# Eleven tiles of 384 grouped tokens in place of nine of 512

**Profile.** One profiled execution on the slowest core, in us unless ns is written; L12 is line 12 of the kernel. 1 busy time (PEld: TensorE's weight loads), 2 busy tenths in 40 slices (PEclk: granted clock), 3 DMA queues, 4 the chain that ended last, 5 costly groups with the idle time before them and its releaser, 6 DMA issues.

```text
span 1838.2 us, 27976 instructions
## 1 busy us (share of the span) xinstructions
PE 1665.6 (91%) x9395; PEld 1066.6 (58%) x9395; DVE 1271.1 (69%) x2776; ACT 977.7 (53%) x1720; POOL 665.8 (36%) x656
## 2 busy tenths in 40 slices
PE   5875899998998989899899999999999989999997
PEld 2443444433697744454348875444336779888886
DVE  7863777774363766676635476776745987999995
ACT  2322476767455357676564515766575434545451
POOL 4432122215455343333245522232143461333333
PEclk9998799999999978899889999999889999999999
DMA  7721332331001213223210113333312445455552
GB/s 244 249 85 54 102 111 88 101 116 53 19 1 43 75 53 110 82 65 97 82 40 12 38 54 90 107 91 92 117 52 90 125 137 160 126 148 139 151 139 26
DMA packets 103710, 172.94 MB, mean 94 GB/s; under 512 B 13771, under 2 KB 58755, under 8 KB 103279
## 3 DMA queue, kind: packets, MB, share of 16 engines
q1 hardware_dynamic: 96848, 161.42, 28.8%
q0 software_dynamic: 6720, 9.74, 2.8%
HBM read 119.08 MB, written 51.53 MB: 93 GB/s over the span
## 4 chain that ended last, share of the span: by engine, by line
PE 55%; DVE 18%; ACT 8%; issue 7%; DMA 5%; POOL 4%; SPq 2%; DVEq 0%; ACTq 0%; POOLq 0%
PE ps L2153 17%; PE ps L2238 8%; PE ps L2206 8%; PE ps L2192 7%; PE ps L2316 6%; PE ps L2174 5%; ACT Pr L2000 3%; DMA heads_t<-stage 3%; DVE G L1755 2%; DVE X L1475 2%; PE ps L2292 1%; DVE negmax L1398 1%; DVE G L1757 1%; ACT HQ L1975 1%; DVE GT L1324 1%
## 5 line engine op out<-in xcount | busy, mean ns | idle before, releaser
L1398 DVE TENSOR_REDUCE negmax<-ps 128x1 f32<-128x512 f32 x768 | 488.1, 680 | 231.5 <-PE ps L2174 228.3
L2000 ACT ACTIVATE Pr<-ps 128x512 f32<-128x512 f32 x768 | 410.7, 602 | 213.1 <-PE ps L2192 212.9
L2013 ACT ACTIVATE g<-ps,b1col 128x512 f32<-128x512 f32 x189 | 129.9, 688 | 279.6 <-PE ps L2153 250.6
L2192 PE MATMUL ps<-QK 55*128 55x512 f32 x768 | 241.0, 517 | 35.2 <-ACT Pr L2000 24.4
L2238 PE MATMUL ps<-W2a,G 128*128 128x288 f32 x1548 | 235.5, 302 | 9.4 <-DVE rowt L1413 5.4
L2238 PEld LDWEIGHTS ps<-W2a,G 128*128 128x128 f32 x1548 | 220.3, 191 | 23.6 <-DVE G L1757 13.0
L2206 PE MATMUL ps<-Pr,V 128*32 128x512 f32 x1536 | 223.2, 655 | 0.0
L2174 PE MATMUL ps<-QK 54*128 54x512 f32 x768 | 197.4, 448 | 22.4 <-DMA QK<-HQ 9.0
L2192 PEld LDWEIGHTS ps<-QK 55*128 55x128 f32 x768 | 92.9, 193 | 200.8 <-ACT Pr L2000 105.2
L2153 PE MATMUL ps<-HQ,W1a 128*128 128x512 f32 (+1 forms) x693 | 184.6, 406 | 7.5 <-ACT g L2013 7.5
L1755 DVE CAST G<-g 128x512 fp32r<-128x512 f32 x183 | 103.6, 566 | 98.1 <-ACT g L2013 96.6
(11 more groups left out here) (291 smaller groups left out, 2480.5 us busy)
## 6 DMA issues: line engine op xcount, KB each, us to landing
QK<-heads_t SPq DMA_DIRECT2D x192, 144.0 KB
heads_t<-stage SPq DMA_DIRECT2D x96, 252.0 KB
raw<-in_w SPq DMA_DIRECT2D x30, 576.0 KB
raw<-in_w SPq DMA_DIRECT2D x34, 432.0 KB
QK<-heads_t SPq DMA_DIRECT2D x192, 72.0 KB
tok_rows<-blank SPq DMA_DIRECT2D x4, 2700.0 KB, 20.6
XG<-tok_rows SPq DMA_DIRECT2D x9, 720.0 KB, 4.3
WA<-in_ada_w SPq DMA_DIRECT2D x3, 1728.0 KB
```

The costliest lines, as they stand in the source:

```text
L1398: dve.tensor_reduce(negmax[:, m % 2, h, t:t + 1], ps[:, row_bank(l, s, i), :], AX, ALU.max, negate=True).then_inc(a_free, 1)
L2000: act.activation(Pr[:, t % 2, 2 * half + pair, :], ps[:, (16 * s + u) % 3, :], ACT.Exp, scale=SCALE).then_inc(b_free, 1)
L2013: act.activation(g32[:, n % 2, :], ps[:, hidden_bank(l, s), :], ACT.Gelu if l == 1 else ACT.Gelu_apprx_tanh, bias=b1col[:, v % 4 if l == L ...
L2192: mm(ps[:, k % 3, :], QK[r:r + QROW + 1, g, 1, pair, 128 * t:128 * t + 128], QK[r:r + QROW + 1, g, 0, pair, :], start=True, stop=True).the ...
```

**Starting point.**

| | us |
|---|---|
| median of 3 runs (1831.49 to 1842.0) | 1838.39 |
| the profiled execution's time | 1839.96 |
| its span | 1838.2 |
| TensorE busy in the span | 1665.6 (91%) |
| VectorE busy | 1271.1 (69%) |
| ScalarE busy | 977.7 (53%) |
| GpSimd busy | 665.8 (36%) |

**Computes.**

```python
xn = _modulate(_ln(x), sh_mlp, sc_mlp)
xf = xn.reshape(-1, C)                                   # 2048 tokens x 288
topk_logits, topk_idx = jax.lax.top_k(xf @ w_gate, 2)
gates = jax.nn.softmax(topk_logits, axis=-1)
cw = jnp.sum(jax.nn.one_hot(topk_idx, 4, dtype=xf.dtype) * gates[..., None], axis=1)
hmid = jax.nn.gelu(jnp.einsum('tc,ech->eth', xf, w1) + b1[:, None, :], approximate=True)   # 1152 hidden
eo = jnp.einsum('eth,ehc->etc', hmid, w2) + b2[:, None, :]
moe = jnp.einsum('te,etc->tc', cw, eo).reshape(B, N, C)
return x + g_mlp[:, None, :] * moe
```

**Change tried.** The grouped tokens are cut into tiles of 384 (`TN`, three times 128) in place of 512, and there are eleven of them in place of nine. The table of experts, the transfers, the transposes, the hidden values, the gelu, `G`, the products, the results and the indirect adds of these tiles are by three token tiles of 128; the four windows of the first sequence, and the other layers, keep 512. In the last tile one token tile is multiplied along the way and two after it, where it was two and two. The diff, without the parts that only rename a count:

```diff
@@ -41,7 +41,9 @@
 
 
 LAST, SEL = LAYERS - 1, B - 1
-GROUPED = 2 * SEL + EXPERTS[-1] - 1
+TG = 3
+TN = 128 * TG
+GROUPED = (2 * SEL * N + EXPERTS[-1] * (TN - 1)) // TN
 
 
 FRONT = EXPERTS[-1]
@@ -221,6 +223,11 @@
     return out
 
 
+def acc(U):
+
+    return TT * min(U, WBASE[LAST] + FRONT) + TG * max(U - WBASE[LAST] - FRONT, 0)
+
+
 def tile_of(v):
 
     return v - FRONT if FRONT <= v < FRONT + GROUPED else None
@@ -264,7 +271,7 @@
     if 0 <= i < GROUPED - 1:
         out += [(1, "xg", l, i + 1, 0), (14, "ext", l, i + 1, 0)] + [(11 + 2 * c, "lng", l, i + 1, c) for c in range(3)]
     if i >= 0:
-        out += [(6 + 2 * t, "gsum", l, i, t) for t in range(TT)]
+        out += [(6 + 2 * t, "gsum", l, i, t) for t in range(TG)]
     if v == WINDOWS[l] - 1:
         out += [(21, "fin", l, v, 0), (21, "yadd", l, i, 0)]
     return out
@@ -522,10 +529,10 @@
         filled = rest("filled", [128, 4])
         before = rest("before", [128, 4])
         jump = rest("jump", [128, 4])
-        tidx = rest("tidx", [128, 8])
-        ind = rest("ind", [128, 3, 8])
-        where = rest("where", [128, 2, 8])
-        tab = rest("tab", [128, 2, 8], U32)
+        tidx = at(o_squares + 736, "tidx", [128, GROUPED - 1])
+        ind = at(o_squares + 608, "ind", [128, 3, GROUPED - 1])
+        where = rest("where", [128, 2, GROUPED - 1])
+        tab = rest("tab", [128, 2, GROUPED - 1], U32)
         pidu = rest("pidu", [128, TT], U32)
         pidx = rest("pidx", [128, TT])
         assert start + here[0] <= nc.sbuf_usable_end, here[0]
@@ -766,6 +773,10 @@
 
         FINAL = FT * (WBASE[LAYERS] - 1)
 
+        def wide_of(n):
+
+            return N if n < FT * (WBASE[LAST] + FRONT) else TN
+
         def g_at(n):
             return GL[:, n - FINAL - 3] if n >= FINAL + 3 else G[:, n % 3]
 
@@ -977,8 +988,8 @@
                 row = 0
                 if v > 0:
                     sp.wait_ge(table_ready, 1)
-                    row = sp.value_load(tab[0:1, 1, v - 1:v], min_val=0, max_val=XROWS - N)
-                sp.dma_start(XG[v % 2][:, :, :], tok_rows[bass.ds(row, N), :].rearrange("(t p) c -> p t c", p=128)).then_inc(xg_in[v % 2], 16)
+                    row = sp.value_load(tab[0:1, 1, v - 1:v], min_val=0, max_val=XROWS - TN)
+                sp.dma_start(XG[v % 2][:, 0:TG, :], tok_rows[bass.ds(row, TN), :].rearrange("(t p) c -> p t c", p=128)).then_inc(xg_in[v % 2], 16)
 
             def first_rows(b):
 
@@ -1152,7 +1163,8 @@
                     else:
                         hi, lo, rows = parts(target(kind, l, i), k)
                         hi = hi if k < 2 else hi[32:64]
-                    pool.tensor_tensor(lo, act32[rows, h % 2, :], hi.bitcast(F32), ALU.subtract).then_inc(low_done, 1)
+                    n = TN if kind == "lng" else N
+                    pool.tensor_tensor(lo[:, 0:n], act32[rows, h % 2, 0:n], hi[:, 0:n].bitcast(F32), ALU.subtract).then_inc(low_done, 1)
                     pool.wait_ge(low_done, h + 1)
                 elif kind == "out":
                     n = STEPS * l + i
@@ -1223,11 +1235,11 @@
                         pool.wait_ge(init_out, 16 * (B - 1))
                         pool.wait_ge(out_done, 16)
                     pool.wait_ge(ext_ready, i + 1)
-                    for t in range(TT):
-                        pool.wait_ge(res_ready, TT * i + t + 1)
+                    for t in range(TG):
+                        pool.wait_ge(res_ready, TG * i + t + 1)
                         pool.indirect_dma_start(out_rows, bass.IndirectOffsetOnAxis(ids[:, i % 2, t:t + 1], 0),
                                                 res[i % 2][:, t, :], None, compute_op=ALU.add).then_inc(ys_out, 16)
-                    pool.wait_ge(ys_out, 16 * TT * (i + 1))
+                    pool.wait_ge(ys_out, 16 * TG * (i + 1))
                 elif kind == "gexp":
 
                     pool.wait_ge(logits, i + 1)
@@ -1407,21 +1419,21 @@
                 if U > 0:
                     dve.wait_ge(fin_done, min(U, WBASE[LAST]))
                 if l == LAST and v == WINDOWS[l] - 1:
-                    dve.wait_ge(ys_out, 16 * TT * (GROUPED - 2))
-                for t in range(TT):
-                    dve.wait_ge(acc_full, TT * U + t + 1)
+                    dve.wait_ge(ys_out, 16 * TG * (GROUPED - 2))
+                for t in range(TT if l < LAST or v < FRONT else TG):
+                    dve.wait_ge(acc_full, acc(U) + t + 1)
                     dve.tensor_tensor(rowt[:, t, :], ps[:, t, 0:C], b2_at(l, v), ALU.add).then_inc(acc_free, 1)
                     if l == LAST and v == WINDOWS[l] - 1:
-                        dve.wait_ge(acc_free, TT * U + t + 1)
+                        dve.wait_ge(acc_free, acc(U) + t + 1)
                         dve.tensor_tensor(res[(v - FRONT) % 2][:, t, :], rowt[:, t, :], gsum[:, t, :], ALU.mult).then_inc(res_ready, 1)
                 if l == LAST and v == WINDOWS[l] - 1:
                     return
                 if l == LAST and v >= FRONT:
                     i = v - FRONT
                     if i >= 2:
-                        dve.wait_ge(ys_out, 16 * TT * (i - 1))
-                    for t in range(TT):
-                        dve.wait_ge(acc_free, TT * U + t + 1)
+                        dve.wait_ge(ys_out, 16 * TG * (i - 1))
+                    for t in range(TG):
+                        dve.wait_ge(acc_free, acc(U) + t + 1)
                         dve.tensor_tensor(res[i % 2][:, t, :], rowt[:, t, :], gsum[:, t, :], ALU.mult).then_inc(res_ready, 1)
                     return
                 if l < LAST:
@@ -1443,22 +1455,22 @@
 
             def extras(l, i):
 
-                side = XG[i % 2][:, :, CW:PAY]
+                side = XG[i % 2][:, 0:TG, CW:PAY]
                 dve.wait_ge(xg_in[i % 2], 16 * (i // 2 + 1))
                 if i >= 2:
-                    dve.wait_ge(ys_out, 16 * TT * (i - 1))
-                dve.tensor_copy(ids[:, i % 2, :], side[:, :, 7]).then_inc(dve_done, 1)
+                    dve.wait_ge(ys_out, 16 * TG * (i - 1))
+                dve.tensor_copy(ids[:, i % 2, 0:TG], side[:, :, 7]).then_inc(dve_done, 1)
                 step()
                 weight = side[:, :, 0]
                 if i > 0:
                     dve.tensor_scalar(mine[:, :], tidx[:, 0:4], where[:, 0, i - 1:i], 1.0, ALU.subtract, ALU.is_equal).then_inc(dve_done, 1)
                     dve.wait_ge(dve_done, step())
-                    dve.tensor_tensor(seen[:, 0], side[:, :, 0:4], bc3(mine[:, :], TT), ALU.mult).then_inc(dve_done, 1)
+                    dve.tensor_tensor(seen[:, 0, 0:TG], side[:, :, 0:4], bc3(mine[:, :], TG), ALU.mult).then_inc(dve_done, 1)
                     dve.wait_ge(dve_done, step())
-                    dve.tensor_reduce(cwt[:, :], seen[:, 0], AX, ALU.add).then_inc(dve_done, 1)
+                    dve.tensor_reduce(cwt[:, 0:TG], seen[:, 0, 0:TG], AX, ALU.add).then_inc(dve_done, 1)
                     dve.wait_ge(dve_done, step())
-                    weight = cwt[:, :]
-                dve.tensor_tensor(wgt[:, i % 2], side[:, :, 4:7], weight.unsqueeze(2).broadcast_to([128, TT, SEL]),
+                    weight = cwt[:, 0:TG]
+                dve.tensor_tensor(wgt[:, i % 2, 0:TG], side[:, :, 4:7], weight.unsqueeze(2).broadcast_to([128, TG, SEL]),
                                   ALU.mult).then_inc(dve_done, 1)
                 dve.wait_ge(dve_done, step())
                 dve.sem_inc(ext_ready, 1)
@@ -1519,11 +1531,11 @@
 
             def table():
 
-                dve.wait_ge(setup_done, 16)
+                dve.wait_ge(setup_done, 7 + GROUPED)
                 dve.tensor_scalar(filled[:, :], tot[:, :], 0.0, None, ALU.is_gt).then_inc(dve_done, 1)
                 dve.wait_ge(dve_done, step())
-                for k in range(1, SEL):
-                    dve.scalar_tensor_tensor(out=filled[:, :], in0=tot[:, :], scalar=float(N * k), in1=filled[:, :],
+                for k in range(1, REGION // TN):
+                    dve.scalar_tensor_tensor(out=filled[:, :], in0=tot[:, :], scalar=float(TN * k), in1=filled[:, :],
                                              op0=ALU.is_gt, op1=ALU.add).then_inc(dve_done, 1)
                     dve.wait_ge(dve_done, step())
 
@@ -1534,12 +1546,12 @@
                 for e in range(1, 4):
                     dve.tensor_tensor(before[:, e:e + 1], before[:, e - 1:e], filled[:, e - 1:e], ALU.add).then_inc(dve_done, 1)
                     dve.wait_ge(dve_done, step())
-                dve.tensor_scalar(jump[:, :], filled[:, :], -float(N), float(REGION), ALU.mult, ALU.add).then_inc(dve_done, 1)
+                dve.tensor_scalar(jump[:, :], filled[:, :], -float(TN), float(REGION), ALU.mult, ALU.add).then_inc(dve_done, 1)
                 step()
                 for e in range(3):
                     dve.tensor_scalar(ind[:, e, :], tidx[:, :], before[:, e + 1:e + 2], None, ALU.is_ge).then_inc(dve_done, 1)
                     step()
```

(47 more changed lines are left out.)

**After the run.** New time over old: 1.0064, so slower.

| | before | after |
|---|---|---|
| median, us (16 runs each) | 1834.16 (1826.7 to 1845.25) | 1845.1 (1839.52 to 1857.25) |
| ratio to before, 95% interval | | 1.0064 [1.0046, 1.0082] |
| profiled execution, us | 1839.96 | 1857.25 |
| its span, us | 1838.2 | 1855.3 |
| first tile's row numbers, `ids` (start of the grouped stage), us | 1540.6 | 1546.3 |

The kernel became slower by 0.64%, 10.9 us between the medians. The profiled execution after is the slowest of its sixteen runs. Of the 17.1 us between the two spans, 5.7 us arise before the first grouped tile, where nothing was changed but small things (in the profiled executions of the experiments, with either tile, the stage begins anywhere from 1526.7 to 1535.8 us, so this start moves from run to run); the stage itself, from the first tile's ids to the end, grew from 297.6 to 309.0 us.

The account below looks back on a forecast made before the run. VectorE was taken to become the limit at about 25.2 us a tile: ten intervals (252 us) plus an end of 41 us make 293 against 297 us, about 4 us less, so 1834 us, between 1822 and 1848 us.

Parts of the forecast that it names:

- TensorE bounds the tiles of 512 and needs about 23.6 us for one of 384: Grouped tiles, last stage: TensorE sets the 30.8 us pace; three quarters of it plus fixed instruction parts is about 23.6 us.
- VectorE becomes the limit with some 24.9 us of work a tile: Grouped tiles of 384: about 9.3 us of VectorE work stays, the other 19.4 us shrinks to 15.6, 24.9 in all.
- Six splits, ids and weights: VectorE work that does not shrink with the tile: six weight pieces of about 1.35 us each, ids and weights, some 9.3 us.
- A tile takes VectorE's work and 0.3 us, 25.2 us: Grouped tiles of 384: with VectorE as the limit at 24.9 us of work, a tile takes about 25.2 us.
- End of 41 us after the last tile's preparation: End of the grouped stage: about 41 us instead of 46, as the last tile is shorter and splits no weights.
- The eight intervals before: Kernel before, from the first tile's preparation to the last tile's: eight intervals of about 31 us, then 46 us to the end.
- The way to end slower: Gate sums and weight splits share three steps, VectorE outruns three G buffers' slack, TensorE stalls: 1848 us; slower, chance 0.13.

**Why the prediction was wrong.**

A saving of about 4 us was forecast, and the kernel lost 10.9 us. That its 1845.1 us still lies between the 1822 and 1848 us of the forecast is partly luck: the forecast started from 1838.4 us, the median of three runs before, and sixteen runs gave 1834.2 us.

The main cause: with 384 tokens TensorE needs 23.0 us for a tile and passes through a step in 2.4 to 2.8 us, but three steps in a row cost VectorE some 3.6 us each, because the weight splits in them (the low parts of the next tile's weights) do not shrink with the tile, and two of GpSimd's operations hold it up by another 1.3 us in the third. So once a tile VectorE is late with `G`, the split gelu result that TensorE multiplies next, and TensorE stands still for 2.0 us; in most tiles it then runs at half clock for some 3 us, which costs some 0.8 us more. With smaller waits and a first tile of 29.8 us that is 26.8 us a tile on average, and the grouped stage grew from 297.6 to 309.0 us. Neither half makes the kernel slower by itself: with VectorE's weight splits cut to 32 columns, and GpSimd's operations as they were, TensorE did not wait between the tiles and the kernel took 1813.7 us; with GpSimd's operations cut to 32 columns, and the splits as they were, the stall was 0.7 us, the tile 23.8 us and the kernel 1818.6 us in its one run. Beside these runs the kernel before the change took 1834.4 us.

- **TensorE bounds the tiles of 512 and needs about 23.6 us for one of 384: right.** With the weight splits cut to 32 columns TensorE never waited between tiles and took 23.0 us. The saving that the smaller padding offers is real, but the two kernels that show it leave out a part of the work.
- **VectorE becomes the limit with some 24.9 us of work a tile: too high, and it is not its total that limits.** It is busy 178.8 of 200 us in the kernel after, 23.7 us of a tile of 26.5 us, hardly above TensorE's 23.0 us, and some 2 us of that is GpSimd's doing. Six splits, ids and weights were put at 9.3 us and take 8.1 us: 1.35 us was read for each of the six pieces, but the three of the second weights take 1.05 us when nothing disturbs them.
- **A tile takes VectorE's work and 0.3 us, 25.2 us: wrong, and this is the step that failed.** It took VectorE's work and 2.8 us. With 512 VectorE sat idle for 2.3 us a tile, behind a full TensorE; the sum let 0.3 us of that remain, and all of it did. In the light steps of nearly every tile VectorE still waits 1.1 to 1.4 us for the gelu, and that time did not go to the heavy steps. By the order of the program TensorE computes hidden values only two steps ahead, so VectorE can neither work ahead nor fall further behind; no run changed that look-ahead. In a heavy step VectorE has a cast, a subtract, a weight split and a gate sum (part of the weights of the tile's tokens), 3.65 us from one cast to the next, where a step of TensorE is 2.4 to 2.8 us. With 512 these were 3.8 us against TensorE's 3.2 to 3.7 us, and the stall was 0.17 us a tile.
- **Not in the sum: where GpSimd's operations stretch VectorE's.** How much they do was in it, as the forecast took VectorE's busy time as it stood, 28.6 us a tile, of which 2.7 us went when GpSimd's subtract was cut to 32 columns in the kernel with 512. With 384 they stretch VectorE by about 2 us a tile, casts of 0.36 us to 1.03 to 1.17 us, and two of the stretched operations now stand in the last heavy step. With GpSimd's subtract cut the tile of 384 fell from 26.5 to 23.8 us; in a tile of 512 the same cut gained 0.5 us. So the collisions were there before and cost little; the smaller tile laid them bare.
- **Not in the sum: the clock.** The average granted clock in the grouped tiles was 1.00 and is 0.95.
- **End of 41 us after the last tile's preparation: right**, 40.9 us. The eight intervals before are 31.4 us each and not about 31 us; the stage of 297 us was added up with the right value.
- **The way to end slower, steps in which gate sums and splits meet, at 26.6 us a tile and 1848 us: this is what happened**, at 26.8 us and 1845.1 us, though the larger part of the stall came from GpSimd, which it did not name. It was given a chance of 0.13. One step's work added up on either engine, 3.6 against 2.4 to 2.8 us, would have shown the stall, but not its size: without GpSimd's part it is 0.7 us, and the kernel is faster than before.

What the mechanism is not: moving the gate sums to other steps, with no work left out, cut the wait for `G` to 0.67 us but made one of 1.5 to 1.9 us for the emptied accumulators, at 26.4 us a tile and 1838.2 us. So the wait can be moved by order alone but was not removed by it in this one order; whether another order removes it was not tried. The same move with tiles of 512 made the same new wait, and the kernel took 1851.7 us. How much of the lost time is due to the half clock was read from tiles with and without it (26.6 to 26.9 against 25.9 to 26.0 us), and not tried by itself.

**What to carry to other kernels.**

When a tile shrinks, add up each engine's work step by step and not only for the whole tile: work that does not shrink with the tile, here weight splits, meets a shorter step of the other engine, and the slack between the engines is only as deep as the look-ahead, in steps. An engine that is 93% busy behind a full one has waits and collisions that cost little (0.5 us of 30.9 us here) until the full one gets faster. Its idle time there is not a reserve: look at which steps it lies in. Two small delays can each be harmless and cost much in the same step, so see where an operation of a neighbouring engine will fall after the change. A light step is not free time if a deadline follows it: see what the next step's work releases before moving something ahead of it.

**What the runs showed of the hardware.**

A stall of TensorE of 2.0 us in a tile of 26 us, with the engine busy otherwise, was followed by half clock (0.50 of 2.4 GHz, so 1.2 GHz) for some 3 us in most tiles but not in all; stalls of 0.7 us with GpSimd's work cut were followed by none, and the clock stayed at 1.00. The length of the stall alone does not tell whether the clock falls: in one trace it was 1.00 from 1600 to 1606 us and from 1679 to 1685 us, around the ends of stalls of 2.02 and 2.19 us, and 0.60 from 1705 to 1708 us, around the end of one of 2.05 us. With the gate sums moved there were stalls of 1.5 to 1.9 us in each tile, and the clock of six windows of 26 us was still 0.95 to 1.00. The Trainium skill says in "TensorE: Matmul & The Clock Gate", section "What's actually happening", that the array has just these two levels and that activity, not a boost, releases the full one. The traces agree on the two levels: 1.00 and 0.50, with values between them in windows that span a change.

VectorE's cast of 0.36 us took 1.17 us when it began 0.22 us into an operation of GpSimd of 1.16 us, and ended 0.23 us behind it. The Trainium skill describes in "SBUF — State Buffer", section "SBUF: two separate sides", a pair of ports that the two engines share, for certain instructions of VectorE, as an exclusive lock, so that the later one blocks for the other's whole instruction. The trace agrees: the cast was 0.81 us longer, about the 0.94 us that GpSimd's operation still had to run, while a cast at half its speed would take 0.72 us in all (an estimate from its 0.36 us).
